# Gated attention, 16 batches on one core: batch 2's layer-norm statistics placed later in batch 0

### What is the reference?

```python
xn = layernorm(x)                                  # over the last axis, eps 1e-5
s = attention(xn, QK, VO)                          # softmax(xn QK xn^T / sqrt(128)) xn VO
gate, up = xn @ wg.T, xn @ wu.T                    # weights are int32 / 127
g = silu((silu(gate) * up) @ wd.T)
out = x + s * g
```

### Which lines change?

Three moves in the hand-written part for the first batches; no instruction is added or taken out. On VectorE `statistics(2)` with the wait behind it goes from behind batch 0's second `row_max` to behind its third h (`times_up(0, 2)`), and `aggregate` goes behind the next `probsT_part`. On GpSimd `variance_plus_eps(2)` goes behind `xv_hi_part(1)`, `xv_lo_part(0)` and `h_part(0, 0)`.

```diff
@@ gpsimd
             normalise(1, 1)
-            variance_plus_eps(2, 0)
             xv_hi_part(1, 1)
             xv_lo_part(0, 0)
             h_part(0, 0, 0)
+            variance_plus_eps(2, 0)
             inverse_deviation(2)
             centre(2, 0)
             normalise(2, 0)
@@ vector
             row_max(0, 0, 0)
             q_part_half(1)
             row_max(0, 0, 1)
-            statistics(2, 0, 1)
-            wait_to_aggregate(2)
-            aggregate(0)
             gate(0, 1)
             row_max(0, 0, 2)
             xT_part(1, 1)
...
             q_part(1, 1)
             gate(0, 2)
             times_up(0, 2)
+            statistics(2, 0, 1)
+            wait_to_aggregate(2)
             probsT_part(0, 0, 3)
+            aggregate(0)
             probsT_part(0, 0, 2)
             reciprocal(0, 0)
             row_max(1, 1, 1)
```

### Where does the old version spend its time?

How to read it: one execution, slowest core, us unless ns; L and a number is a source line. 1 busy time by engine, 2 the same in 40 slices (tenths; PEclk the granted TensorE clock), 3 DMA queues, 4 the chain that set the end, 5 groups by cost and what they waited for, 6 DMA issues and landing times.

```text
span 233.7 us, 4583 instructions
## 1 busy us (share of the span) xinstructions
PE 227.4 (97%) x1375; PEld 196.9 (84%) x1375; DVE 211.2 (90%) x467; ACT 183.9 (79%) x422; POOL 166.2 (71%) x166
## 2 busy tenths in 40 slices
PE   7989999999999999999999999999999999999994
PEld 5768889898898989889898988989888888988892
DVE  3899799998989899898989989898998989899875
ACT  3587887979698787969979696997969699787961
POOL 3777458869595886958688696858959588844751
PEclk9999999999999999999999999999999999999999
DMA  5600000101201030100301012010401001001002
GB/s 180 213 0 4 0 1 0 48 1 58 80 0 45 0 135 0 45 0 0 135 0 45 0 48 87 0 45 0 132 3 45 0 0 45 0 1 48 32 13 90
DMA packets 5880, 9.21 MB, mean 39 GB/s; under 512 B 624, under 2 KB 2032, under 8 KB 5872
## 3 DMA queue, kind: packets, MB, share of 16 engines
q1 hardware_dynamic: 5440, 8.59, 10.6%
q10 hardware_dynamic: 432, 0.52, 0.6%
HBM read 4.92 MB, written 4.19 MB: 39 GB/s over the span
## 4 chain that ended last, share of the span: by engine, by line
PE 92%; DVE 4%; DMA 1%; ACT 1%; issue 0%; POOL 0%; DVEq 0%
PE front_ps L347 23%; PE score_ps L347 18%; PE ffn_ps L347 14%; PE probsT_ps L426 12%; PE gate_ps L347 10%; PE up_ps L347 9%; PE ffn_ps L482 3%; PE front_ps L357 3%; DMA x_all<-in_x 1%; DVE neg_max L972 1%; DVE act_g L978 1%; PE probsT_ps L347 1%; DVE stats L1058 0%; POOL rstd L228 0%; DVE stats L934 0%
## 5 line engine op out<-in xcount | busy, mean ns | idle before, releaser
L273 POOL TENSOR_TENSOR h_lo<-h,h_hi 128x512 fp32r<-128x512 f32 x47 | 60.1, 1291 | 41.2 <-ACT h_hi L725 41.2
L740 ACT ACTIVATE probs<-score_ps,neg_max 128x512 f32<-128x512 f32 x64 | 44.3, 703 | 2.7 <-DVE neg_max L972 2.7
L972 DVE TENSOR_REDUCE neg_max<-score_ps 128x1 f32<-128x512 f32 x64 | 43.4, 680 | 3.2 <-PE score_ps L347 3.2
L967 DVE TENSOR_TENSOR probsT_lo<-probsT_ps,probsT_hi 128x512 fp32r<-128x512 f32 x64 | 43.3, 682 | 0.4 <-ACT probsT_hi L745 0.4
L745 ACT ACTIVATE probsT_hi<-probsT_ps 128x512 fp32r<-128x512 f32 x64 | 38.3, 603 | 1.3 <-PE probsT_ps L426 1.3
L426 PE MATMUL probsT_ps<-ident,probs 128*128 128x128 f32 x256 | 37.6, 273 | 0.4 <-ACT probs L740 0.4
L751 ACT ACTIVATE tanh_g<-gate_ps 128x512 f32<-128x512 f32 x48 | 29.0, 604 | 10.2 <-PE up_ps L347 10.0
L978 DVE SCALAR_TENSOR_TENSOR act_g<-tanh_g,gate_ps 128x512 f32<-128x512 f32 x48 | 32.8, 683 | 3.0 <-ACT tanh_g L751 2.4
L426 PEld LDWEIGHTS probsT_ps<-ident,probs 128*128 128x128 f32 x256 | 30.5, 140 | 5.3 <-ACT probs L740 0.9
L347 PE MATMUL front_ps<-probsT_hi,xv_hi 128*128 128x256 f32 x124 | 34.7, 280 | 0.0
L347 PE MATMUL front_ps<-probsT_hi,xv_lo 128*128 128x256 f32 x124 | 34.7, 280 | 0.0
(11 more groups left out here) (125 smaller groups left out, 547.5 us busy)
## 6 DMA issues: line engine op xcount, KB each, us to landing
x_all<-in_x SPq DMA_DIRECT2D x15, 256.0 KB, 2.7
out_dram<-x_all SPq DMA_DIRECT2D x15, 256.0 KB, 2.0
out_dram<-x_all SPq DMA_DIRECT2D x2, 128.0 KB, 1.7
wg_i<-in_w_gate_t ACTq DMA_DIRECT2D x1, 192.0 KB, 3.1
wu_i<-in_w_up_t ACTq DMA_DIRECT2D x1, 192.0 KB, 3.2
wd_i<-in_w_down_t SPq DMA_DIRECT2D x1, 192.0 KB, 2.5
x_all<-in_x ACTq DMA_DIRECT2D x1, 128.0 KB, 3.0
x_all<-in_x SPq DMA_DIRECT2D x1, 128.0 KB, 2.8
```

The costliest lines, as they stand in the source:

```text
L273: nc.gpsimd.tensor_tensor(h_lo[p][j][:, :], h[j][:, :], h_hi[p][j][:, :].bitcast(F32), ALU.subtract).then_inc(h_lo_ready[j], 1)
L740: nc.scalar.activation(probs[i][:, :], score_ps[i % 2][:, :], ACT.Exp, bias=neg_max[p][:, i:i + 1], accum_out=row_sum[p][:, i:i + 1]).then ...
L967: nc.vector.tensor_tensor(probsT_lo[p][:, :, s], probsT_ps[i % 2][:, :].rearrange("p (k t) -> p k t", k=TILES), probsT_hi[p][:, :, s].bitc ...
L972: nc.vector.tensor_reduce(neg_max[p][:, i:i + 1], score_ps[i % 2][:, :], AX.X, ALU.max, negate=True).then_inc(max_done[i], 1)
```

### What were the times without the change?

| quantity | value |
|---|---|
| device time, median of 3 runs | 236.03 us (235.52 to 236.10) |
| the profiled execution: its own time | 235.74 us |
| the profiled execution: span of the trace | 233.7 us |
| TensorE (PE) busy | 227.4 us, 97% of the span |
| VectorE (DVE) busy | 211.2 us, 90% |
| ScalarE (ACT) busy | 183.9 us, 79% |
| GpSimd (POOL) busy | 166.2 us, 71% |
| chain of waits, by engine | PE 92%, DVE 4%, DMA 1%, ACT 1% |
| PE waits for other engines, 8 to 50 us | `xT_lo` 0.5 us, `probs` 0.4 us, `h` 0.3 us, once each |

### Did it help?

The kernel needs nearly the same time, 0.19% more.

| quantity | before | after |
|---|---|---|
| device time, median of 20 runs each | 235.68 us (235.50 to 236.10) | 236.13 us (235.76 to 236.72) |
| ratio to the kernel before, 95% interval | | 1.0019 (1.0012 to 1.0025) |
| the profiled execution: its own time | 235.74 us | 236.09 us |
| its span | 233.7 us | 234.1 us |
| PE / DVE / ACT / POOL busy | 97 / 90 / 79 / 71% | 97 / 90 / 78 / 71% |

The change makes the kernel 0.45 us slower: clear of the noise, and small.

The account below looks back on a forecast made before the run. VectorE was taken to bound the kernel where the change acts, TensorE from about 19 us on. Winning 0.65 us early, then putting 1.19 us before the attention product, delays it some 0.4 us: 236.03 + 0.4 = 236.4 us, range 235.5 to 237.0.

Parts of the forecast that it names:

- The early win of 0.65 us, smaller than the 1.19 us taken away: Batch 1's query projection starts 0.65 us earlier; the second gate product still needs its tanh, so VectorE gains some 0.7 us.
- The last probsT_lo at 21.50 us, the attention product at 21.55, a wait of about 1 us: Batch 0's attention: moved work ends the last probsT_lo at 21.50 us, and the attention product starts some 0.4 us later.
- TensorE full from there to the end: From batch 0's attention product on, TensorE is full, so the 0.4 us delay reaches the end.
- GpSimd's later layer norm costs nothing: GpSimd normalises batch 2 at about 23 to 24.2 us instead of 19.51, before the transpose at 26.31: no cost.
- One rival: ScalarE or scores hold the query projection; whole 1.19 us lands before the attention product, 237.1 us; slower by over 0.3%: 0.16.
- The other: TensorE keeps the early 0.65 us at the query projection: 235.4 us, still within 0.3% (chance of that band 0.78).

### Why was the prediction right?

The prediction was a small loss, 236.4 us, some 0.4 us over the kernel before. Measured were 236.13 us over 235.68, a loss of 0.45 us, ratio 1.0019 (1.0012 to 1.0025). The 236.4 lies 0.27 us too high because it was added to the median of three runs, 236.03 us, which lies 0.35 us above the 235.68 of twenty; the mechanism and its size were right. One margin, on GpSimd, had not been looked at and was enough only by luck.

**The main cause.** The moved statistics and aggregates of batch 2 take about 1.2 us of VectorE's time (0.87 and 0.37 us in the chain after the change). Taken from in front of batch 0's second gate product they win 0.68 us, and put in front of the last two `probsT_lo` (the low parts of the transposed probabilities) they lose it again and 0.50 us more, since the attention product waits for those and TensorE has no idle time left behind it. With the change TensorE waits 1.12 us there, and the attention product starts 0.50 us later, counted from a mark ahead of the change, the first gate product of batch 0. Two runs show both halves alone. With three of the four tiles of this work left out at the old place, the attention product started 0.68 us earlier than before and the kernel took 234.78 us, against 235.66 us. With the same three tiles left out at the new place, it started 0.79 us earlier than with the change and the kernel took 235.48 us.

**The early win of 0.65 us, smaller than the 1.19 us taken away.** Right. The gate product had to wait for its tanh, which ended at 12.75 us (12.16 + 0.59); it started 0.72 us earlier counted from the mark (13.60 - 9.54 against 12.78 - 9.44). The query projection started 0.64 us earlier. The idle time of 0.48 us shown in front of that projection was too small a measure, since the matmul ahead of it is shown longer than it holds the engine: its successors start 0.23 us apart and are shown 0.39 us long. The Trainium skill (Perfetto Trace Analysis, section "Tensor Engine Instruction (MATMUL, LD_WEIGHTS)") says that the end of a TensorE instruction is estimated by the profiler and not observed. These overlapping rows agree with it.

**The last probsT_lo at 21.50 us, the attention product at 21.55, a wait of about 1 us.** They came at 21.35 and 21.56 us, with a wait of 1.12 us, in an execution that reached the mark 0.10 us earlier. On the clock of the kernel before that is 21.45 and 21.66 us: the last `probsT_lo` 0.05 us earlier than forecast, the product 0.11 us later. Between the two 0.21 us pass, as in the kernel before (0.20 us, 20.96 to 21.16), and the forecast had left 0.05 us for it. Both errors are small and of opposite sign, and 0.50 us stand against the 0.4 forecast.

**TensorE full from there to the end.** Right: of the 0.50 us at the attention product 0.44 are left at the last products, and 0.45 were measured.

**GpSimd's later layer norm costs nothing.** Right for this change, with the wrong margin. Normalising ran from 23.23 to 24.27 us, ahead of the transpose at 26.69, and with GpSimd's move alone the kernel took 235.74 us against 235.66 (ratio 0.9991 to 1.0009). But the transpose was not the nearest deadline. GpSimd's last `h_lo` of batch 0 (the low part of h, the product of gate and up) has to end before VectorE's second h of batch 1 overwrites its buffer. In the kernel before that left 2.12 us (24.91 to 27.03 us), with the change 0.61 us (26.82 to 27.43 us). The prediction had not looked at it. With statistics and aggregates moved another step back, behind the last `probsT_lo`, this was overdrawn: VectorE waited 0.48 us for it and the kernel took 236.60 us. With part of the `h_lo` work also put ahead of the layer norm on GpSimd the wait vanished and it took 235.87 us.

**The rivals.** One rival had ScalarE or the scores hold the query projection at its old place, for a clear loss at 237.1 us (its own sum, 236.03 + 1.19, makes 237.2). It did not come: the projection started 0.64 us earlier. The other had TensorE keep the early 0.65 us, for 235.4 us. Moving the work just past the attention product's inputs would not have kept it either: with statistics and aggregates behind the last `probsT_lo` the attention product started 0.67 us earlier, and then TensorE waited 0.62 us for the first h of batch 1. VectorE has no free 1.2 us between the early place and that h.

### What carries over to other kernels?

On an engine without gaps, work that is moved later only changes which consumer pays: add up what stands between the old place and each later deadline, and ask at each one how long the bottleneck engine will wait. Here three deadlines lay within 7 us: the last `probsT_lo` with no slack and the first h of batch 1 with some 0.5 us, both in the kernel before, and a buffer still read by GpSimd with 0.6 us once the layer norm stood later, against 1.2 us of work. And compare traces from a mark ahead of the change: the same untouched instruction started at 9.22 to 9.86 us in eight traces, a spread as large as such effects.

### What did the runs show of the hardware?

A wait can cost more than its length. With VectorE's moves alone, and GpSimd's variance step left at its old place, TensorE stood idle for 3.08 us, and its granted clock fell. The stretches of that run (window, length, busy time and count of PE, PEld, DVE, ACT and POOL, then the granted clock, DMA share and GB/s):

```profile
22.00:22.50 0.50, 0.00 (x0) 0.00 (x0) 0.50 (x2) 0.00 (x0) 0.50 (x1) 1.00 0.00 0
22.50:23.00 0.50, 0.00 (x0) 0.00 (x0) 0.50 (x1) 0.47 (x1) 0.50 (x1) 0.85 0.00 0
23.00:23.50 0.50, 0.08 (x1) 0.11 (x1) 0.09 (x1) 0.50 (x3) 0.50 (x2) 0.50 0.00 0
...
26.00:26.50 0.50, 0.50 (x5) 0.50 (x5) 0.00 (x0) 0.00 (x0) 0.42 (x2) 0.73 0.00 0
26.50:27.00 0.50, 0.50 (x6) 0.50 (x5) 0.00 (x0) 0.00 (x0) 0.50 (x1) 1.00 0.00 0
```

The clock went from 2.4 GHz (1.00) to 1.2 GHz (0.50) in the wait and came back at about 26 us; the 24 matmuls of the attention product took 4.35 us of the chain instead of 3.06 with the whole change. Two of the four runs, at a mean granted clock of 0.993, took 239.30 and 240.01 us, the two at 1.00 took 238.66 and 238.89 us. In the 1.12 us wait of the change itself the clock stayed at 1.00. The Trainium skill (TensorE: Matmul & The Clock Gate, section "What's actually happening") gives two states, 1.2 GHz for an idle array and 2.4 GHz for a busy one. These rows agree, with the 0.85 and 0.73 as stretches that hold some of both.

A short wait, too, cost a little over its length: with statistics and aggregates behind the last `probsT_lo`, behind the wait of 0.62 us for the first h of batch 1, the second matmul started 0.34 us after the first one (24.29 and 24.63 us), against 0.24 us in the kernel before (24.06 and 24.30 us).
